# The select in three parts, and ScalarE moving an item's transposed probabilities out of PSUM in the step of their transposes

## The chip, the cores and the metric

The kernel runs on one core of a Trainium2 chip. The metric is the device time of one execution in microseconds, as the median of several runs. The engines are called PE (TensorE), DVE (VectorE), ACT (ScalarE), POOL (GpSimd) and SP (SyncE). Each works through a program of its own, and they meet at semaphores.

## The reference

An audio tower in fp32 on four sequences of 750 frames with 23 features. A context of five frames goes through a linear layer, a ReLU and a batch norm, which leaves 746 tokens of 128 channels per sequence. Four residual blocks follow, each on a layernorm of its input:

```
h = h + attention_0(layernorm(h))   # 8 heads, rotary, masked softmax
h = h + memory(layernorm(h))        # product keys: 8 heads x top 8 rows of a table of 16384,
                                    # gelu(x . down[row]) * softmax weight, times up[row], summed
h = h + attention_1(layernorm(h))   # conv over 3 tokens, q k v; 8 heads; softmax over the 16 best keys
h = h + experts(layernorm(h))       # top 2 of 8 experts' gates, hidden width 512 each
```

In attention 1 the scores of a query are kept only for its 16 highest keys: all others get the weight zero, and the softmax runs over the 16.

## The kernel before, in words

Tokens are laid out in 24 tiles of 125 rows, six to a sequence. An item of attention is one head of one tile, so each attention has 192 items. The memory layer handles one tile at a time.

The three layers overlap. All engines walk through the same written steps `k` from -10 to 200 (`for k in range(K_FIRST, K_END)`, L711, L1036, L1554). A step has up to three kinds of work: ticks of attention 0 (`tick0`), a piece of the memory layer, and from step 57 on one item `n = k - 57` of attention 1. Step 200 holds item 143. The last 48 items (144 to 191, `alone`) run in a loop of their own with another select (POOL subtracts instead), and the expert layer follows.

The memory layer needs for each tile 64 rows of the table per token. POOL issues 64 indirect DMAs (L1642), 16 for each of four chunks of a ring; before each chunk it waits until the ring's chunk has been released (`ring_free`, L1638, whose wait the profile writes as L1639). The pieces of a tile `g` are spread over steps: the ranking (`rank_step`, eight pieces, pieces 6 and 7 long on DVE), then ten pieces `u` from step `8g + 3` (`mix_steps`). In pieces 0, 1, 4 and 5 DVE makes the dot products of a chunk (L1364, 16 of them); in pieces 2, 3, 6 and 7 ACT scales the upper halves (L938, 16 of them); in pieces 3, 4, 7 and 8 PE sums them (L596); in piece 9 DVE adds the sum to the tokens (L1396), which releases the last chunk.

Attention 1 for item `n`, by engine:

- PE in its step `n` (`tick1`, L662): the scores of item n+1 (L449, L450) once DVE says that the score bank has been read, then `transposes` of item n-1 (L464), then `values` of item n-2 (L479). After them come the sums of the memory layer, the projections for the next sequence (L426, L533, L539) and the ranking matmuls. `transposes(n)` waits for two semaphores: `pt_ready` (L455), that ACT has moved item n-1 out of the two PSUM banks, and `p_ready` (L457), that DVE has made the probabilities of item n.
- ACT in its step `n`: `exp_all(n)` (L832), a piece of projection if there is one, `move(1, n - 2)` (L855, PSUM to SBUF), `copy_scores(n + 1)` (L827), the ranking copies and then the scaling of the memory layer (L938).
- DVE in its step `n`: `top16(n)`, a generator that is interleaved with the memory layer's pieces: a max of 8 (L1155), the negated maximum (L1159, which releases `exp_all`), a match_replace (L1161), a second max (L1165), a second match_replace (L1169), and the select (L1175), one scalar_tensor_tensor over 746 columns that keeps the exponentials where the scores were replaced. Between these are four `yield`s. At each of them the step's code (L1565 to L1567) runs the next piece of the memory work, and when that is at its end, the next piece of the ranking. What is left of both runs after the select.

So a step's order on every engine is the written one, and what a step costs is set by whichever wait ends last.

Of the kernel before, what the change touches and what calls it, by code (L numbers as in the profile page):

```python
# [7 lines left out]
ALU = mybir.AluOpType  # L8
# [5 lines left out]
T_REAL = T_IN - CONTEXT + 1  # L14
# [22 lines left out]
NEG = -1.0e30  # L37
# [18 lines left out]
SPLIT = 2 + 3 * 125  # L56
HALVES0 = ((0, SPLIT), (SPLIT, T_PAD))
PAIRS_SPLIT = 125


def audio_tower(nc, t):

    with ExitStack() as ctx:
# [3 lines left out]
        def sem(name):  # L67
            return ctx.enter_context(nc.semaphore(name))
# [74 lines left out]
        def s1_banks(n):  # L143
            return BANK_Y if alone(n) and n % 2 else 0
# [44 lines left out]
        p_ready = sem("p_ready")  # L189
# [112 lines left out]
        def ticks0(k):  # L302
            if k < K_TILE1:
                return range(SOLO + k - K_FIRST, SOLO + k - K_FIRST + 1)
            if k == K_TILE1:
                return TICKS_TILE1
            j, n, total = k - C_STEPS.start, len(C_STEPS), TICKS0 + 1 - TICKS_TILE1.stop
            return range(TICKS_TILE1.stop + total * j // n, TICKS_TILE1.stop + total * (j + 1) // n) if j < n else range(0)
# [15 lines left out]
        ITEMS1, D_ITEMS = TILES * B, TILES * (B - 1)  # L324
# [20 lines left out]
        def gating(n):  # L345
            return [GATES[n - D_ITEMS]] if n - D_ITEMS in GATES else []
# [445 lines left out]
        def _(act):  # L792
# [30 lines left out]
            def copy_scores(n):  # L823
                act.wait_ge(s_ready, 1)
                act.sem_inc(s_ready, -1)  # L825
                at_s = 512 * s1_banks(n)
                act.copy(s1[n % 2][:, 0:T_REAL], psum[0:ROWS, at_s:at_s + T_REAL]).then_inc(s_here, 1)  # L827
# [19 lines left out]
            def move(layer, n):  # L847
                act.wait_ge(t_ready, 1)
                act.sem_inc(t_ready, -1)
                if layer == 0:  # L850
                    w = ROWS * chunks0[n // H % TPB]
                    act.copy(pt[n % 2][:, 0:w], bank[BANK_PT][0:ROWS, 0:w]).then_inc(pt_ready, 1)
                else:
                    two = psum[0:ROWS, 512 * BANK_PT:512 * (BANK_PT + 2)].rearrange("p (a n) -> p a n", a=2)
                    act.copy(pt[n % 2].rearrange("p (a n) -> p a n", a=2),  # L855
                             two[:, :, 0:375]).then_inc(pt_ready, 1)
# [36 lines left out]
            def project_first(k):  # L893
                for b in project_step(k, 0):
                    root(TPB * b, TPB * (b + 1))
                for b in project_step(k, 1):
                    copy_turned(xTb, then=(xTb_ready,))

            def project_piece(k):
                for w in range(3):  # L900
                    for b in project_step(k, 2 + w):
                        project1(b, w)
# [41 lines left out]
            def mix_piece(k):  # L944
                for _, u in mix_steps(k):
                    if u in (2, 3, 6, 7):
                        yield from pk_up({2: 0, 3: 1, 6: 2, 7: 3}[u])
# [88 lines left out]
            for k in range(K_FIRST, K_END):  # L1036
                early, n = ticks0(k), k - A1_AT
                mix = mix_piece(k)
                project_first(k)
                if n < 0:  # L1040
                    project_piece(k)
                for j, m in enumerate(early):
                    tick0(m, k if j == 0 else None)
                    next(mix, None)
                if n >= 0:
                    exp_all(n)
                    project_piece(k)
                    between_items(n, BANK_Y, BANK_Y)
                    if n >= 2:
                        move(1, n - 2)  # L1050
                if n >= -1:
                    copy_scores(n + 1)
                if not early:
                    rank_piece(k)
                for _ in mix:
                    pass
                step_end(k)


            for n in range(D_ITEMS, ITEMS1 + 2):  # L1060
                if D_ITEMS < n <= ITEMS1:
                    exp_rest(n - 1)
                if n < ITEMS1:
                    exp_all_alone(n)
                    between_items(n, BANK_X, BANK_X)
                    for b, i, f in gating(n - 2):
                        gates(b, i, f, BANK_X)
                move(1, n - 2)
                if n + 1 < ITEMS1:
                    copy_scores(n + 1)  # L1070
            finish_copy()
# [26 lines left out]
        def _(dve):  # L1098
# [52 lines left out]
            def top16(n):  # L1151
                s_n, w_n, p_n = (a[:, 0:T_REAL] for a in (s1[n % 2][0:ROWS], w_b[n % 2], pr[n % 3]))
                top = m16[:, n % 2, :]
                scores_read(n)
                dve.max(top[:, 0:8], s_n).then_inc(top_self, 1)  # L1155
                yield
                dve.wait_ge(top_self, 1)
                dve.sem_inc(top_self, -1)
                dve.tensor_scalar(negmax[:, n % 3:n % 3 + 1], top[:, 0:1], -SCALE1, None,  # L1159
                                  ALU.mult).then_inc(s_max, 1)  # L1160
                dve.match_replace(w_n, top[:, 0:8], s_n, NEG).then_inc(top_self, 1)  # L1161
                yield
                dve.wait_ge(top_self, 1)
                dve.sem_inc(top_self, -1)
                dve.max(top[:, 8:16], w_n).then_inc(top_self, 1)  # L1165
                yield
                dve.wait_ge(top_self, 1)
                dve.sem_inc(top_self, -1)
                dve.match_replace(w_n, top[:, 8:16], w_n, NEG).then_inc(top_self, 1)  # L1169
                yield  # L1170
                dve.wait_ge(top_self, 1)
                dve.sem_inc(top_self, -1)
                dve.wait_ge(e_ready, 1)
                dve.sem_inc(e_ready, -1)
                dve.scalar_tensor_tensor(p_n, w_n, NEG, p_n, ALU.is_equal, ALU.mult).then_inc(p_ready, 1)  # L1175

            def top16_alone(n):
                s_n, w_n = s1[n % 2][:, 0:T_REAL], w_rest[n % 4]
# [32 lines left out]
            def rotate_part(b, j, bk):  # L1211
# [14 lines left out]
                elif f == 0:  # L1226
                    dve.tensor_tensor(QK[:, par, 1, 0:2], a[:, 0:2], c[:, 0:2], ALU.add)
                    settle(dve.tensor_tensor(packed(QK[:, par, 1, 2:KEYS0], PAIRS_SPLIT), seen(a[:, 2:], PAIRS_SPLIT),
                                             seen(c[:, 2:], PAIRS_SPLIT), ALU.add))
                else:  # L1230
                    n_pairs = PAIRS0 - PAIRS_SPLIT
                    settle(dve.tensor_tensor(packed(QK[:, par, 1, 2 + 2 * PAIRS_SPLIT:KEYS0], n_pairs), seen(a, n_pairs),
                                             seen(c, n_pairs), ALU.add))
# [199 lines left out]
            for s in range(Q_SLOTS):  # L1433
                ins = dve.memset(q_slot[s][:, :], 0.0)
# [3 lines left out]
            for j in range(2 * B):  # L1438
# [4 lines left out]
                ins = dve.bn_stats(stats[:, j, :], yT[:, at_y:at_y + HALF])  # L1443
# [110 lines left out]
            for k in range(K_FIRST, K_END):  # L1554
                early, n = ticks0(k), k - A1_AT
# [164 lines left out]
```

## Time and profile before

| | |
|---|---|
| median of 3 runs | 3035.96 us (3032.63 to 3040.48) |
| the profiled execution | 3035.7 us, its span 3033.9 us |
| granted TensorE clock, mean | 0.848 of full speed |
| PE busy | 2343.1 us, 77% |
| DVE busy | 2103.2 us, 69% |
| POOL busy | 1860.9 us, 61% |
| ACT busy | 1532.2 us, 51% |

Busy shares are means over stages with different limits. The page's table of 40 slices of the span (75.8 us each, one digit per slice in tenths) shows the stages: POOL stands at 7 from slice 13 to slice 31, falls to 2 and 3, and rises again in the last slices; DVE stands at 7 and 8 in the same stretch; PE is at 9 only in the expert layer at the end. The memory layer's first gather is issued at 129 us and the last at 2348.7 us. Attention 1 begins at 916 us, and its items alone begin at 2434 us.

How to read the rows further down: a timeline row gives the start, the duration, the engine, the line and the operation with its operands; in brackets stands how long the engine had been idle before it and what ended that. "issue" means that the engine waited for nothing that the profile shows, and DVEq, POOLq, PEq or ACTq with a line is a wait in the engine's own queue at that line.

### The profile page before, as it was taken

How to read it: one execution, taken by the hardware profiler on the slowest of the kernel's cores; microseconds unless marked ns; L12 is line 12 of the kernel's file. 1: busy time of each engine (PE TensorE's matmuls, PEld its weight loads, DVE VectorE, ACT ScalarE, POOL GpSimd, SP SyncE). 2: the span in 40 equal slices, each digit the busy share in tenths (PEclk: the TensorE clock that was granted, in tenths of full speed). 3: DMA queues.
4: the chain of work that ended last, by engine and by line, in shares of the span. 5: the costliest groups of instructions: out<-in, count | busy, mean ns of one | idle time of the engine just before them, and what ended most of it. 6: DMA issues, size and time to landing. Idle time of an engine off the chain costs nothing. (4 is left out here: it accounts for less than half of the span.)

```text
span 3033.9 us, 45032 instructions
## 1 busy us (share of the span) xinstructions
PE 2343.1 (77%) x11680; PEld 1602.0 (53%) x11680; DVE 2103.2 (69%) x8078; ACT 1532.2 (51%) x3268; POOL 1860.9 (61%) x1780
## 2 busy tenths in 40 slices
PE   5677787787867677786777677877776688889999
PEld 3445555565645455564565455655555466644444
DVE  3444535444568877787888878788876678867776
ACT  2334535445545544554554544554444466666665
POOL 0253546456767777777777777777777023346776
PEclk7788988797977788778877888878878889999999
DMA  3122223223323333333333333333333010000000
GB/s 67 32 82 56 82 65 87 62 74 93 96 84 103 100 99 102 100 99 100 100 99 100 100 100 101 102 98 99 100 99 101 2 59 3 1 1 4 7 4 7
DMA packets 91891, 217.82 MB, mean 72 GB/s; under 512 B 37665, under 2 KB 40892, under 8 KB 91398
## 3 DMA queue, kind: packets, MB, share of 16 engines
q0 software_dynamic: 73728, 201.42, 23.2%
q1 hardware_dynamic: 17503, 13.49, 1.8%
q8 instruction: 99, 1.62, 0.2%
q14 instruction: 139, 1.13, 0.1%
q10 hardware_dynamic: 422, 0.16, 0.0%
HBM read 210.35 MB, written 1.53 MB: 70 GB/s over the span
## 5 line engine op out<-in xcount | busy, mean ns | idle before, releaser
L1642 POOL DMA_INDIRECT arena<-in_tables,idx x1536 | 1543.8, 1005 | 805.3 <-issue 452.3
L479 PE MATMUL psum<-att,v_b 125*17 125x125 f32 x3392 | 528.3, 311 | 50.6 <-PEq L475 50.6
L464 PE MATMUL psum<-ident,att 125*125 125x125 f32 x1696 | 325.1, 328 | 281.4 <-PEq L458 280.6
L464 PEld LDWEIGHTS psum<-ident,att 125*125 125x125 f32 x1696 | 280.7, 231 | 371.4 <-issue 359.0
L938 ACT ACTIVATE arena<-arena,vals 125x128 f32<-125x128 f32 x1536 | 465.7, 391 | 10.6 <-ACTq L934 6.5
L479 PEld LDWEIGHTS psum<-att,v_b 125*17 125x17 f32 x3392 | 343.7, 110 | 170.0 <-issue 78.1
L1364 DVE CUSTOM_DVE_ANT_0 arena<-arena,xn 125x128 f32<-125x128 f32 x1536 | 340.8, 286 | 84.4 <-DMA arena<-in_tables,idx 81.0
L596 PE MATMUL psum<-arena,ident 125*125 125x128 f32 (+1 forms) x2624 | 385.9, 307 | 4.3 <-PEq L593 4.2
L596 PEld LDWEIGHTS psum<-arena,ident 125*125 125x125 f32 x2624 | 348.9, 199 | 45.6 <-issue 28.2
L832 ACT ACTIVATE att<-att,negmax 125x746 f32<-125x746 f32 x144 | 131.8, 915 | 468.5 <-ACTq L831 465.0
L449 PE MATMUL psum<-QK,q_slot 128*125 128x512 f32 x384 | 250.5, 739 | 138.7 <-PEq L447 138.7
L1140 DVE CUSTOM_DVE_ANT_0 att<-psum,stage 125x375 f32<-125x375 f32 (+3 forms) x192 | 100.6, 526 | 348.9 <-DVEq L1137 345.3
L1658 POOL TENSOR_TENSOR att<-att 128x500 f32<-128x500 f32 x192 | 238.3, 1245 | 109.5 <-POOLq L1657 109.1
L1617 DVE TENSOR_TENSOR att<-psum,arena 128x1000 f32<-128x1000 f32 x192 | 229.0, 1198 | 99.7 <-DVEq L1616 98.9
L1092 ACT ACTIVATE att<-att,cols 128x1000 f32<-128x1000 f32 x192 | 215.9, 1129 | 115.1 <-ACTq L1091 114.8
L820 ACT ACTIVATE att<-att,negmax 125x375 f32<-125x375 f32 (+3 forms) x192 | 113.0, 589 | 269.0 <-ACTq L819 267.4
L1652 POOL TENSOR_TENSOR att<-att,stage 125x746 f32<-125x746 f32 x48 | 78.6, 1637 | 249.7 <-POOLq L1650 249.7
L827 ACT COPY att<-psum 125x746 f32<-125x746 f32 x192 | 150.6, 784 | 124.7 <-ACTq L825 118.7
L774 PE MATMUL psum<-att,arena 128*128 128x500 f32 x384 | 194.1, 587 | 11.5 <-PEq L773 11.4
L759 PE MATMUL psum<-xT,arena 128*128 128x500 f32 x384 | 192.7, 585 | 0.0
L444 PE MATMUL psum<-QK,q_slot 128*125 128x375 f32 (+3 forms) x384 | 186.4, 572 | 0.0
L1155 DVE MAX8 m<-att 125x8 f32<-125x746 f32 x144 | 134.6, 934 | 72.6 <-DVEq L1146 71.8
(170 smaller groups left out, 3270.1 us busy)
## 6 DMA issues: line engine op xcount, KB each, us to landing
arena<-in_tables,idx POOLq DMA_INDIRECT x1536
q_slot<-QK SPq DMA_DIRECT2D x384, 7.8 KB
arena<-in_W SPq DMA_DIRECT2D x2, 2048.0 KB, 10.2
arena<-in_x SPq DMA_DIRECT2D x5, 186.5 KB
stage<-in_mask SPq DMA_DIRECT2D x1, 793.5 KB
pkwq<-in_pkwq SPq DMA_DIRECT2D x1, 512.0 KB, 13.2
pkkeys<-in_pkkeys SPq DMA_DIRECT2D x1, 512.0 KB, 13.6
out<-h_tok SPq DMA_DIRECT2D x2, 250.0 KB
```

What stands on the lines that cost most here:

```text
L449: pe.matmul(bank[at_bank][0:ROWS, :], lhsT, KT[:, 0:512], start=True, stop=True)
L464: ins = pe.transpose(dst, pr[n % 3][:, ROWS * c:ROWS * (c + 1)], ident[0:ROWS, 0:ROWS])
L479: ins = pe.matmul(bank[BANK_O][row:row + VW, column:column + ROWS], v_b[:, par, h, c, :], pt[n % 2][:, ROWS * c:ROWS * (c + 1)], start=(c ...
L596: ins = pe.matmul(sum_bank[:, 0:C * w], ident[0:ROWS, 0:ROWS], G[0:ROWS, c, r:r + w, C:2 * C] if w > 1 else G[0:ROWS, c, r, C:2 * C], star ...
L759: pe.matmul(bank[m % FF_RING][:, 0:GROUP], w1[:, m, :], xT[:, g * GROUP:(g + 1) * GROUP], start=True, stop=True).then_inc(z_ready, 1)
L774: pe.matmul(y_bank[g % 2][:, 0:GROUP], w2[:, m, :], g_sum[m % FF_RING], start=(m == 0), stop=(m == FCH - 1)).then_inc(chunk_done, 1)
L938: ins = act.activation(up, up, ACT.Copy, scale=vals[:, k:k + 1])
L1092: act.activation(zg[m % FF_RING], zg[m % FF_RING], ACT.Gelu, bias=col("b1", m)).then_inc(g_ready, 1)
L1364: ins = dve.tensor_tensor_reduce(down, down, xn2[:, g % 3, :], 1.0, 0.0, ALU.mult, ALU.add, xdot[:, k:k + 1])
L1617: dve.tensor_tensor(zg[m % FF_RING], bank[m % FF_RING][:, 0:GROUP].unsqueeze(1).to_broadcast([C, 2, GROUP]), gate[:, :, g * GROUP:(g + 1) ...
L1642: pool.indirect_dma_start(out=G[:, c, r, :], out_offset=None, in_=t["tables"], in_offset=bass.IndirectOffsetOnAxis(ap=idx[p][:, k:k + 1], ...
L1658: pool.tensor_tensor(g_sum[m % FF_RING], zg[m % FF_RING][:, 0, :], zg[m % FF_RING][:, 1, :], ALU.add).then_inc(gs_ready, 1)
```

## The change

Two edits. First, the select of `top16` is done in three instructions, over the columns 0 to 250, 250 to 500 and 500 to 746, with a `yield` after the first and after the second, so six `yield`s instead of four. Second, ACT's steps with `n >= 1` move item n-1 instead of item n-2, and do so behind `copy_scores(n + 1)` instead of in front of it. The loop of the items alone starts without a move (at item 144), as item 142 has been moved by then.

```
+THIRDS = ((0, 250), (250, 500), (500, T_REAL))
...
                     exp_all(n)
                     project_piece(k)
                     between_items(n, BANK_Y, BANK_Y)
-                    if n >= 2:
-                        move(1, n - 2)
                 if n >= -1:
                     copy_scores(n + 1)
+                if n >= 1:
+                    move(1, n - 1)
                 if not early:
                     rank_piece(k)
...
-                move(1, n - 2)
+                if D_ITEMS < n:
+                    move(1, n - 2)
...
                 dve.wait_ge(e_ready, 1)
                 dve.sem_inc(e_ready, -1)
-                dve.scalar_tensor_tensor(p_n, w_n, NEG, p_n, ALU.is_equal, ALU.mult).then_inc(p_ready, 1)
+                for j, (begin, end) in enumerate(THIRDS):
+                    if j:
+                        yield
+                    ins = dve.scalar_tensor_tensor(p_n[:, begin:end], w_n[:, begin:end], NEG, p_n[:, begin:end],
+                                                   ALU.is_equal, ALU.mult)
+                ins.then_inc(p_ready, 1)
```

## Rows read from the trace of the kernel before

**Rows 1.** Groups by line, 905 to 2350 us; busy us, mean ns | idle before
```profile
L1642 POOL DMA_INDIRECT arena<-in_tables,idx x1085 | 1109.8, 1023 | 335.3 <-issue 318.0 <-POOLq L1639 15.5 <-POOLq L1636 1.8
```

**Rows 2.** The gather's line over the whole span; ns min/median/max, first and last start
```profile
L1642 POOL DMA_INDIRECT arena<-in_tables,idx x1536: 940/946/2653, 129.2 to 2348.7; - x192
```

**Rows 3.** Timeline of POOL: the last long stop, and the longest after it
```profile
900.98 0.94 POOL L1642 DMA_INDIRECT arena<-in_tables,idx  x1 [6.75 <-POOLq L1639]
...
2010.58 0.95 POOL L1642 DMA_INDIRECT arena<-in_tables,idx  x1 [2.77 <-POOLq L1639]
```

**Rows 4.** Waits of DVE and POOL, 905 to 2350 us: total us, times, longest
```profile
DVE arena L1364 <- DMA arena<-in_tables,idx: 71.1, 21, 6.2
...
POOL arena L1642 <- POOLq L1639: 15.5, 37, 2.8
```

**Rows 5.** Timeline of DVE: its waits for a gather around 1850 to 2139 us
```profile
1839.44 0.29 DVE L1364 CUSTOM_DVE_ANT_0 arena<-arena,xn 125x128 f32<-125x128 f32 x1 [3.92 <-DMA arena<-in_tables,idx]
...
2139.20 0.29 DVE L1364 CUSTOM_DVE_ANT_0 arena<-arena,xn 125x128 f32<-125x128 f32 x1 [0.41 <-DMA arena<-in_tables,idx]
```

**Rows 6.** Timeline of POOL and DVE, 1802 to 1817 us: gathers beside the select
```profile
1802.65 0.18 DVE L1377 SCALAR_TENSOR_TENSOR gl<-gl,xdot 125x32 f32<-125x32 f32 x1
1802.74 0.68 DVE L1274 TENSOR_TENSOR pair_s<-s 125x512 f32<-125x512 f32 x1
...
1803.35 0.93 DVE L1175 SCALAR_TENSOR_TENSOR att<-att 125x746 f32<-125x746 f32 x1
1803.52 1.58 POOL L1642 DMA_INDIRECT arena<-in_tables,idx  x1 [0.30 <-issue]
...
1814.12 1.29 DVE L1315 TENSOR_TENSOR onehot<-onehot,i8f 125x512 f32<-125x512 f32 x2
1814.42 2.65 POOL L1642 DMA_INDIRECT arena<-in_tables,idx  x1 [0.30 <-issue]
1815.32 0.93 DVE L1175 SCALAR_TENSOR_TENSOR att<-att 125x746 f32<-125x746 f32 x1
1816.16 1.22 DVE L1321 TENSOR_REDUCE r_ij<-onehot 125x128 f32<-125x1024 f32 x1
```

**Rows 7.** Timeline of POOL and DVE at 1561 us: two tensor_tensors in a row
```profile
1561.38 1.27 DVE L1306 TENSOR_TENSOR onehot<-iota,pos_ij 125x512 f32<-125x512 f32 x2
1561.41 2.06 POOL L1642 DMA_INDIRECT arena<-in_tables,idx  x1 [0.30 <-issue]
```

**Rows 8.** Timeline behind the last gather, 2351 to 2385 us
```profile
2351.41 0.29 DVE L1364 CUSTOM_DVE_ANT_0 arena<-arena,xn 125x128 f32<-125x128 f32 x1 [9.90 <-DMA arena<-in_tables,idx]
...
2369.31 0.89 PE L464 MATMUL psum<-ident,att 125*125 125x125 f32 x6 [3.10 <-PEq L458]
2369.58 4.79 ACT L938 ACTIVATE arena<-arena,vals 125x128 f32<-125x128 f32 x16
...
2372.23 4.67 PE L596 MATMUL psum<-arena,ident 125*125 125x128 f32 x32
...
2380.13 3.76 PE L596 MATMUL psum<-arena,ident 125*125 125x128 f32 x32
...
2384.14 0.29 DVE L1396 TENSOR_TENSOR h_tok<-h_tok,psum 125x128 f32<-125x128 f32 x1 [7.87 <-DVEq L1393]
```

**Rows 9.** The same timeline, 2393 to 2435 us
```profile
2393.95 1.59 PE L464 MATMUL psum<-ident,att 125*125 125x125 f32 x6 [4.86 <-PEq L458]
...
2398.09 0.86 PE L426 MATMUL psum<-ident,stage 125*128 125x125 f32 x6
...
2400.39 0.67 DVE L1245 TENSOR_SCALAR stage<-stage,cols 128x750 f32<-128x750 f32 x1 [3.19 <-DVEq L1243]
...
2416.29 0.94 DVE L1155 MAX8 m<-att 125x8 f32<-125x746 f32 x1 [1.96 <-DVEq L1146]
...
2423.84 0.94 DVE L1155 MAX8 m<-att 125x8 f32<-125x746 f32 x1 [1.78 <-DVEq L1146]
...
2434.11 0.94 DVE L1181 MAX8 m<-att 125x8 f32<-125x746 f32 x1 [4.70 <-DVEq L1146]
```

## The prediction, made before the changed kernel was run

> **What bounds the kernel now.** I read the page's 40 slices first. Both edits live in the steps of attention 1 that overlap the memory layer, 916 to 2434 us, so the question is what sets the pace there. DVE looks busiest, but the second view, the groups by line, says otherwise: in the 1445 us from 905 to 2350 us POOL issues 1085 gathers [rows 1]. Busy and idle before them make 1109.8 + 335.3 = 1445.1 us, all of the stretch, and the idle time is nearly all "issue", the 0.30 us that stands ahead of every gather. POOL thus never rests: the last long stop for a free ring chunk is the one of 6.75 us that ends at 900.98 us [rows 3]. The third view, the waits, confirms it from the other side: 21 times DVE waits for a gather to land, 71.1 us in all, while POOL's own waits for the ring are 15.5 us in 37 pieces [rows 4]. A piece of 0.30 us is the normal spacing, so only 15.5 - 37 x 0.30 = 4.4 us are real, mostly the 2.77 us stop at 2010 us [rows 3].
>
> POOL is the bound until its last gather at 2348.69 us [rows 2]. DVE then waits 9.90 us for that chunk [rows 8], and from 2351.4 us to the items alone at 2434.11 us [rows 9] no gather is outstanding: there the chain between DVE, PE and ACT sets the end. I call this stretch the drain. Behind it the items alone and the experts follow with unchanged work, so whatever moves 2434.11 moves the end by as much.
>
> The fourth view, the timelines of POOL and DVE side by side, shows what a gather costs. The median is 0.946 us [rows 2], the mean in the stretch 1.023 [rows 1]: 1085 x 0.077 = about 83 us of excess. It has one cause. A gather issued at 1803.52 took 1.58 and ended at 1805.10; the select that ran beside it ended at 1804.28, so the gather ended 0.82 after the select [rows 6]. The gather at 1814.42 started inside two tensor_tensors with the select right behind them, and ended at 1817.07, again 0.82 after the select's end at 1816.25 [rows 6]. I find the same 0.81 to 0.82 at every long gather next to a DVE operation with two SBUF inputs; a max, match_replace or find_index beside a gather costs it nothing. The price in this pattern is an extra 0.63 us at 1803.52 and 1.70 us at 1814.42.
>
> **The change part by part.**
>
> Split, DVE time. A scalar_tensor_tensor of 746 columns lasts 0.93 us and one of 32 columns 0.18 [rows 6]: 1.05 ns a column and about 0.15 fixed, of which about 0.09 overlaps the next instruction (the select starts at 1803.35, its follower 0.84 later). A third of 250 columns lasts 0.41 and takes 0.32 of the engine. Three take 0.97 instead of 0.84: +0.13 us an item. In the bounded stretch the 71.1 us of gather waits [rows 4] cover 136 x 0.13 = 18 us; uncovered it would be those 18. In the drain some 8 items pay it, 1 us, contained in the walk below.
>
> Split, what goes between the thirds. The two new yields put something there only if memory or ranking work is left. Going through the eight kinds of steps: where the ranking is at piece 6, the cast and eight small maxes come between thirds 1 and 2 and a small subtract between 2 and 3; at piece 7 it is the reduce, then the index computation. In the other six kinds nothing is left, and the three thirds stand directly behind each other.
>
> Split, POOL. This is the term on the bound. If POOL cannot enter between two adjacent two-input operations, adjacent thirds are one block of 1.06 us instead of 0.93. The rows say it cannot: at 1561.41 a gather started with the first of two tensor_tensors, each about 0.68, and ended 0.82 after the second [rows 7], and at 1814.42 it waited past one such boundary and past that to the select [rows 6] (the same 2.65 in 16 of 16 tiles of the stretch). So:
> - Six kinds of steps, 103 items in the stretch, of which 76 delay a gather: 76 x 0.13 = +9.9 us.
> - Piece 6, 16 items, excess before 0.53 on average (0.63 at 1803.52): the tensor_tensor of 0.68 plus one third blocks less long. POOL asked about 0.31 after the select began, where the first third is just over, so most of it goes; two lone thirds can hit again for about 0.1. -0.4 x 16 = -6.4 us.
> - Piece 7, 16 items: the block now ends 0.52 earlier (0.93 - 0.41), and the second third, behind the reduce of 1.22 [rows 6], falls on the next gather for about 0.2: -0.32 x 16 = -5.1 us.
> Sum -1.6 us. The bounds are wide, as where gathers fall against selects can shift: each of six kinds can go by about 0.3 us either way in 17 tiles, which makes +-12 us together.
>
> The Trainium skill, SBUF — State Buffer, section "SBUF: two separate sides", says that DVE and GpSimd share a port pair as an exclusive lock held for the whole instruction, and the loser fully blocks. The trace agrees about the blocking (0.82 us behind the select's end); by the same rule a lock ends with its instruction, so POOL would get in between thirds, which is rival A below.
>
> Move, PE. Before, `transposes(n-1)` waits at `pt_ready` for a move that ACT makes only behind `exp_all(n)`, so PE stands idle: 3.10 us at 2369.31, 4.86 at 2393.95 [rows 8, 9], with values, sums and projections queued behind. After, that move was made one ACT step earlier and the transposes run right behind the scores. Under the POOL bound this gains nothing but slack. In that slack the 4.4 us of ring stops lie, each behind a sequence's projection; I take 4.0 of them as gone (bounds 0 and 4.4).
>
> Move, ACT. It now waits for the transposes of its own step, ahead of the scaling of the memory layer. Queued behind it are the ranking copies, L938 and the next `exp_all`. PE needs 0.89 to 1.59 us for them, by the clock [rows 8, 9], so ACT comes up to that much later. ACT is half idle; DVE asks for `exp_all` only at the select. Taken at 0, covered by the gather waits; the price without cover is a rival.
>
> The drain, walked with the durations of the rows. (a) Item 137: the transposes run behind the scores instead of at 2369.31, so the first sums (L596) start when ACT's scaling allows, about 2368.4 instead of 2372.23. The second sums need the scaling that ends at 2374.4 [rows 8] and PE free: the next item's scores, transposes and values are through at 2375.9, so they start there instead of at 2380.13. DVE's wait of 7.87 shrinks by 4.2 us. (b) Item 139: the turn at 2398.09 stands behind transposes that waited 4.86 [rows 9]; without it the turned tokens are copied before DVE is ready for the convolution, and its 3.19 wait [rows 9] goes. (c) Items 142 to 144: DVE waits 1.96, 1.78 and 4.70 for copied scores [rows 9]. PE is busy with projections here and stays so; ACT copies scores before it moves, which saves some 0.8, and PE starts earlier. I get item 142 8.9 us earlier than before, item 143 9.5 and item 144 9.3, with the thirds paid. Bounds: -4.2 (only a) to -12 (half of c's waits gone as well). I take -9.3, since a and b are waits whose releaser is named.
>
> Sum: 3035.7 (the profiled execution, 0.3 below the median) - 9.3 - 4.0 - 1.6 = 3020.8 us.
>
> **The rivals.**
>
> A, POOL enters between the thirds. Then no gather waits longer than one third. The excess of the selects in the six kinds, 36 us over 103 items when each long gather is set against the select beside it (103 x 0.35, between nothing and the 0.63 of [rows 6]), falls by two thirds, -24, and the +9.9 is not paid: 3020.8 - 24 - 9.9 = 2987 us. For it: in the rows every block was made of different tiles' work, and the thirds are one tile's. By the rule of the Trainium skill above (SBUF — State Buffer, "SBUF: two separate sides") it would be the outcome. Against it: the two tensor_tensors that one gather sat out [rows 7], and the 16 cases.
>
> B, slower: DVE takes over as the pace. The place is ACT's wait ahead of L938 in the four scaling steps of a tile. Up to 0.9 us each plus 8 x 0.13 make 4.6 us a tile, against 71.1 / 17 = 4.2 us of cover. It decides where DVE has no gather wait, such as from 1840 to 2139 us [rows 5], 3.5 tiles, and in a like stretch after the first projection, 3 tiles: 6.5 x 4.6 = +30 us as ring stops, with no ring stop gained, and the drain's gain: 3035.7 + 30 - 9 = 3057. Against it: ACT is idle half of the time, and PE catches up.
>
> C, no difference: the drain gives only (a), and the gathers fall unluckily by some 5 us beyond the +9.9 with nothing gained at pieces 6 and 7, or by phase: 3035.7 - 4.2 + 5 = 3036. For it: phases are not mine to compute. Against: b's releaser is clear.
>
> **How the numbers follow.** Forecast 0.62 (own range 3006 to 3033), A 0.08, B 0.12, C 0.18. About 0.3% or 9 us is what a measurement tells from no change: faster means under 3026.9. Of the forecast case about seven in ten lie below that, 0.44, with A 0.52, and a little of C's: faster 0.55. Slower is B with a little of C: 0.14. Same 0.31. The range reaches to C's upper half and part of B, and leaves A out: 3000 to 3042.
>
> **What would show it.** In the changed kernel's groups by line, L1175's successor has three times the count at about 0.41 us each. PE's wait at the transposes, after 2350 us, falls to near nothing, L1396's wait of 7.87 shows about 3.7, the convolution's 3.19 is gone, and the first item alone starts some 9 us closer to the last gather's end. The last gather starts at about 2343. In each tile the gather of 2.65 us is one of about 2.13. Wrong: gathers that end 0.82 after the first of three adjacent thirds (A); POOL stops of several us in each tile with gather waits of DVE gone (B); a last gather at 2350 or later with the mean of a gather at 1.03 or above (C).

## The result and the profile after

The changed kernel takes 2992.68 us (median of 4 runs, 2990.96 to 3003.11) against 3034.51 us for the kernel before, measured beside it: a ratio of 0.9866 [0.9839, 0.9893], so 42 us faster. The forecast was 3020.8 us and its range began at 3000. The direction was right; size and main reason were not. The profiled execution took 2992.0 us, with a span of 2990.2 us and a mean granted clock of 0.866 (before 0.848).

The gathers first: the line over the whole span, the group from 905 us to the last gather, and the waits from 905 to 2320 us. They answer to [rows 1, 2, 4].

```profile
L1650 POOL DMA_INDIRECT arena<-in_tables,idx x1536: 940/946/2140, 129.9 to 2311.9; - x192
...
L1650 POOL DMA_INDIRECT arena<-in_tables,idx x1086 | 1075.7, 991 | 332.7 <-issue 319.3 <-POOLq L1647 11.3 <-POOLq L1644 2.1
...
POOL arena L1650 <- issue: 319.3, 1044, 1.5
...
DVE arena L1372 <- DMA arena<-in_tables,idx: 81.6, 22, 9.8
```

The median gather is the same 946 ns, the mean has fallen from 1023 to 991 ns, and the longest from 2653 to 2140 ns. The last gather starts at 2311.9 instead of 2348.7 us. POOL is still the bound: almost all its idle time is issue. DVE waits for gathers as long as before: the 81.6 us hold the wait of 9.8 us behind the last gather, which the 71.1 us of [rows 4] do not. Without it they are 71.8 us, so DVE did not take over as the pace.

Where the 43.7 us between the two profiled spans went, read off the two traces. "Excess" is the sum, over the gathers behind 905 us, of what each took beyond 0.946 us. It is added up from durations rounded to 0.01 us; with unrounded ones each total below is 0.5 to 0.9 us smaller, and the differences are the same within 0.5 us.

| part | before | after | difference | forecast |
|---|---|---|---|---|
| excess of the gathers | 84.9 | 49.9 | -35.0 | -1.6 |
| POOL's stops for the ring behind the long one at about 900 us, beyond the 0.30 spacing | 4.8 | 1.8 | -3.0 | -4.0 |
| first item of attention 1, start | 916.1 | 917.5 | +1.4 | 0 |
| last gather to the items alone | 85.4 | 81.3 | -4.2 | -9.3 |
| items alone to the end | 599.8 | 597.0 | -2.8 | 0 |

The excess is what was missed. The excess is sorted by the operation that runs on DVE when POOL asks. POOL's request is put 0.14 us behind the recorded start of the gather, an estimate: an undelayed gather of 0.946 us less the 0.82 us leaves 0.13. The selects' part fell from 42.7 us (87 gathers) to 19.5 us: 7.4 where three thirds stand together, 12.1 at thirds between ranking work. The ranking's products' part fell from 27.3 to 15.7 us in 16 gathers.

Timelines after: a step in which three adjacent thirds stand alone, then the products' step of a tile. Columns as in [rows 6].

```profile
1802.30 1.07 DVE L1181 SCALAR_TENSOR_TENSOR att<-att 125x250 f32<-125x250 f32 x3 [0.26 <-DVEq L1177]
...
1802.52 1.03 POOL L1650 DMA_INDIRECT arena<-in_tables,idx  x1 [0.30 <-issue]
...
1793.17 1.29 DVE L1323 TENSOR_TENSOR onehot<-onehot,i8f 125x512 f32<-125x512 f32 x2
...
1794.37 0.42 DVE L1181 SCALAR_TENSOR_TENSOR att<-att 125x250 f32<-125x250 f32 x1
1794.70 1.22 DVE L1329 TENSOR_REDUCE r_ij<-onehot 125x128 f32<-125x1024 f32 x1
1795.83 0.41 DVE L1181 SCALAR_TENSOR_TENSOR att<-att 125x250 f32<-125x250 f32 x1
...
1793.47 2.13 POOL L1650 DMA_INDIRECT arena<-in_tables,idx  x1 [0.30 <-issue]
1795.91 1.29 POOL L1650 DMA_INDIRECT arena<-in_tables,idx  x1 [0.30 <-issue]
```

The first gather ends at 1803.55. Minus the 0.82 us known from before that is 1802.73, the end of the *first* third (1802.30 + 0.41): POOL was let in while the second third stood ready behind it. The gather at 1793.47 ends at 1795.60, which is 0.82 behind 1794.78, the end of the third. It waited past the boundary of the two products and past the one behind them. In 16 of 16 tiles the gather that meets the products ends only behind the third: in 11 POOL asks in the first product and the gather takes 2.12 to 2.14 us, in 5 it asks in the second and takes 1.48 to 1.49. So POOL enters between adjacent two-input operations in one place and not in the other.

### The profile page after: what moved, and what is told of

It reads as the page before. It is cut to its first block and busy times, and to the rows that moved or that the text cites. A ratio compares the mean times of both kernels' runs of the same rounds, so it can differ in the third digit from the quotient of the medians.

```text
span 2990.2 us, 45320 instructions
## 1 busy us (share of the span) xinstructions
PE 2261.9 (76%) x11680; PEld 1578.8 (53%) x11680; DVE 2115.4 (71%) x8366; ACT 1533.7 (51%) x3268; POOL 1825.6 (61%) x1780
## 3 DMA queue, kind: packets, MB, share of 16 engines
q8 instruction: 99, 1.62, 0.2%
## 5 line engine op out<-in xcount | busy, mean ns | idle before, releaser
L1650 POOL DMA_INDIRECT arena<-in_tables,idx x1536 | 1508.6, 982 | 803.8 <-issue 453.9
L481 PE MATMUL psum<-att,v_b 125*17 125x125 f32 x3392 | 469.5, 287 | 64.5 <-PEq L477 64.5
L451 PE MATMUL psum<-QK,q_slot 128*125 128x512 f32 x384 | 265.2, 779 | 280.4 <-PEq L449 280.3
L1372 DVE CUSTOM_DVE_ANT_0 arena<-arena,xn 125x128 f32<-125x128 f32 x1536 | 340.8, 288 | 85.0 <-DMA arena<-in_tables,idx 81.6
L481 PEld LDWEIGHTS psum<-att,v_b 125*17 125x17 f32 x3392 | 316.3, 102 | 160.1 <-issue 88.0
L598 PE MATMUL psum<-arena,ident 125*125 125x128 f32 (+1 forms) x2624 | 375.9, 302 | 6.0 <-PEq L595 5.8
L598 PEld LDWEIGHTS psum<-arena,ident 125*125 125x125 f32 x2624 | 339.0, 193 | 43.8 <-issue 26.5
L1143 DVE CUSTOM_DVE_ANT_0 att<-psum,stage 125x375 f32<-125x375 f32 (+3 forms) x192 | 100.8, 526 | 349.1 <-DVEq L1140 343.6
L466 PE MATMUL psum<-ident,att 125*125 125x125 f32 x1696 | 300.0, 311 | 57.1 <-PEq L460 56.1
L451 PEld LDWEIGHTS psum<-QK,q_slot 128*125 128x125 f32 x384 | 69.4, 226 | 302.2 <-issue 298.4
L776 PE MATMUL psum<-att,arena 128*128 128x500 f32 x384 | 193.2, 585 | 11.5 <-PEq L775 11.4
```

Of the source, the lines that this page charges most:

```text
L451: pe.matmul(bank[at_bank][0:ROWS, :], lhsT, KT[:, 0:512], start=True, stop=True)
L466: ins = pe.transpose(dst, pr[n % 3][:, ROWS * c:ROWS * (c + 1)], ident[0:ROWS, 0:ROWS])
L481: ins = pe.matmul(bank[BANK_O][row:row + VW, column:column + ROWS], v_b[:, par, h, c, :], pt[n % 2][:, ROWS * c:ROWS * (c + 1)], start=(c ...
L598: ins = pe.matmul(sum_bank[:, 0:C * w], ident[0:ROWS, 0:ROWS], G[0:ROWS, c, r:r + w, C:2 * C] if w > 1 else G[0:ROWS, c, r, C:2 * C], star ...
L776: pe.matmul(y_bank[g % 2][:, 0:GROUP], w2[:, m, :], g_sum[m % FF_RING], start=(m == 0), stop=(m == FCH - 1)).then_inc(chunk_done, 1)
L1372: ins = dve.tensor_tensor_reduce(down, down, xn2[:, g % 3, :], 1.0, 0.0, ALU.mult, ALU.add, xdot[:, k:k + 1])
```

## Experiments

Times are medians; ratios are to the kernel before, run beside it on the same chip. In the diffs `-` is the changed kernel unless another is named.

**Each edit alone.** The thirds without the earlier move:

```
+                    if n >= 2:
+                        move(1, n - 2)
                 if n >= -1:
                     copy_scores(n + 1)
-                if n >= 1:
-                    move(1, n - 1)
...
-                if D_ITEMS < n:
-                    move(1, n - 2)
+                move(1, n - 2)
```

> The kernel before with the select in thirds (and its two yields); ScalarE's move stays where it was. Theory L (POOL's gather gets the shared port between two thirds, so a gather waits for the end of one third, 0.41 us, and not of the whole select): the excess of the gathers from 905 to 2350 us falls from 80.6 to about 45 us as in the changed kernel, the last gather is issued at about 2315 and the time is 3034.5 - 35 = about 2999 to 3002. Rival M (the move gives most of it, by rearranging when the selects fall): excess stays near 80 and the time is 3025 to 3035.

Measured: 3004.2 us, 0.9897 [0.9879, 0.9914].

The earlier move without the thirds:

```
-                for j, (begin, end) in enumerate(THIRDS):
...
+                dve.scalar_tensor_tensor(p_n, w_n, NEG, p_n, ALU.is_equal, ALU.mult).then_inc(p_ready, 1)
```

> The changed kernel with the select again in one instruction and four yields; only ScalarE's move is made in the step of the transposes. Theory L: the excess of the gathers stays near 80 us, the drain behind the last gather is 4 us shorter, and the ring stops shrink by 2 to 4: about 3026 to 3030. Rival M: excess near 45 and a time of about 2995 to 3000.

Measured: 3022.5 us, 0.9953 [0.9939, 0.9968], some 4 us below the 3026 to 3030 expected.

The traces, read like the table above:

| kernel | excess | stops | last gather | from it to the items alone |
|---|---|---|---|---|
| before | 84.9 | 4.8 | 2348.7 | 85.4 |
| thirds alone | 45.0 | 11.6 | 2314.3 | 86.5 |
| move alone | 74.4 | 0.4 | 2338.0 | 81.3 |
| both | 49.9 | 1.8 | 2311.9 | 81.3 |

The thirds take 40 us of excess away and pay 6.8 us of it back as stops, such as this one, which both edits together don't have (timeline of POOL, thirds alone):

```profile
1485.97 0.95 POOL L1649 DMA_INDIRECT arena<-in_tables,idx  x1 [3.22 <-POOLq L1646]
```

The move takes the stops and 4.1 us of the drain. It also shows 10.5 us less excess, with selects delayed 76 times instead of 87. No operation of DVE or POOL was changed there, so I take this as a shift of where the gathers fall against the selects; no run isolates it.

The two edits also meet in DVE's slack. These are its waits from 905 us to the last gather: two of the kernel before, then one of the changed kernel, one with the thirds alone and one with the move alone.

```profile
DVE s L1262 <- DVEq L1258: 23.1, 16, 3.2
DVE h_tok L1396 <- DVEq L1393: 17.0, 14, 4.8
...
DVE h_tok L1404 <- DVEq L1401: 3.6, 1, 3.6
...
DVE arena L1371 <- DMA arena<-in_tables,idx: 34.9, 14, 6.5
...
DVE arena L1367 <- DMA arena<-in_tables,idx: 100.8, 24, 9.9
```

The earlier move shortens two waits of DVE for PE, the ranking's scores (23.1 us, afterwards 0.5) and the memory layer's sums (17.0, afterwards 3.6). Alone it turns them into waits for gathers, 100.8 us instead of 71.1. The thirds alone use up such waits, 34.9 us are left, and then stops for the ring appear. Together they leave 71.8.

**Do the yields between the thirds matter?**

```
-                for j, (begin, end) in enumerate(THIRDS):
-                    if j:
-                        yield
+                for begin, end in THIRDS:
```

> The changed kernel without the two yields: the three thirds always stand directly behind each other. Theory L: nearly the same gain, 2992 to 2998, as gathers get in between adjacent thirds, and each long gather beside a select ends 0.82 us after the end of one third. Rival Y (it is the ranking's work between the thirds that lets POOL in): gathers end 0.82 us after the third third, the excess is 80 us or more and the time 3027 to 3037.

Measured: 2992.3 us, 0.9849 [0.9832, 0.9866], not set apart from the change itself. Excess 44.9, stops 3.6, last gather 2309.8. In the products' step the five two-input operations now stand in a row:

```profile
1792.72 1.28 DVE L1321 TENSOR_TENSOR onehot<-onehot,i8f 125x512 f32<-125x512 f32 x2
1793.92 1.06 DVE L1179 SCALAR_TENSOR_TENSOR att<-att 125x250 f32<-125x250 f32 x3
...
1793.03 2.77 POOL L1648 DMA_INDIRECT arena<-in_tables,idx  x1 [0.30 <-issue]
```

The gather ends 0.82 behind the *third* third, past four boundaries. This is so in 9 of 16 tiles; in the other 7 POOL asks in the second product, and the gather takes 2.14 us. There too it ends 0.82 behind the third third, so in 16 of 16 tiles none of the boundaries between the thirds lets it in.

**Sixths instead of thirds** (`SIXTHS = ((0, 125), (125, 250), ...)`, no yields).

> The changed kernel with the select in six parts directly behind each other, no yields. Theory L (the wait of a gather ends with the part it meets): a lone gather waits at most 0.28 us, the excess falls from 45 to about 35 us, DVE pays 3 x 0.07 us more an item, which its waits for gathers cover; ring stops grow a little, 5 us: 2986 to 2994, against 2992 with thirds. Rival P (the gain of the thirds is where gathers and selects happen to fall): no order, anything from 2990 to 3025.

Measured: 2999.26 us, 0.9868 [0.9851, 0.9884], not the 2986 to 2994 expected. Delays at lone selects fall from 7.7 to 2.7 us, but the products' steps grow from 24.9 to 32.0 us, and the stops from 3.6 to 7.9. The last gather is 4.5 us later than with thirds. By the ratios alone the difference is not resolved. The products' step of one tile, with seven boundaries:

```profile
1795.46 1.28 DVE L1321 TENSOR_TENSOR onehot<-onehot,i8f 125x512 f32<-125x512 f32 x2
1795.76 3.00 POOL L1648 DMA_INDIRECT arena<-in_tables,idx  x1 [0.30 <-issue]
1796.66 1.27 DVE L1179 SCALAR_TENSOR_TENSOR att<-att 125x125 f32<-125x125 f32 x6
```

The gather ends 0.82 behind the last sixth (1797.93), in 16 of 16 tiles. So cutting finer helps where a select stands alone and not in a dense run.

**A spacer between two-input operations.** One column, one input, behind the pair sums, between the two one-hot operations, between the two products and behind them; no yields:

```
+            def space(i):
+                dve.tensor_scalar(spaced[:, i:i + 1], iota8[0:ROWS, 0:1], 1.0, None, ALU.mult)
...
+                    if c:
+                        space(2)
                     oh = onehot[:, c, :, :].rearrange("p (h k) i -> p h k i", h=H)
```

> Thirds without yields, and a one-column tensor_scalar of DVE behind each long tensor_tensor of the ranking (L1306, L1315, L1274 of the kernel before), so that no two operations with two SBUF inputs stand directly behind each other there. Theory L: POOL's gather of 2.1 us in each tile becomes one or two of 1.3 to 1.5; the excess falls by 0.5 to 1 us a tile, 8 to 17 us in all: 2976 to 2986. Rival K (something other than adjacency keeps POOL out in these blocks): the gathers of 2.1 us stay and the time is that of the thirds without yields, 2990 to 2995.

Measured: 2982.67 us, 0.9817 [0.98, 0.9833]. Excess 27.5, stops 10.1, last gather 2298.5; the products' steps cost 4.9 us, and no gather takes 2.0 us or more. Timeline with spacers:

```profile
1785.32 0.68 DVE L1330 TENSOR_TENSOR onehot<-onehot,i8f 125x512 f32<-125x512 f32 x1
1785.91 0.14 DVE L1281 TENSOR_SCALAR spaced<-iota 125x1 f32<-125x1 f32 x1
1785.98 0.68 DVE L1330 TENSOR_TENSOR onehot<-onehot,i8f 125x512 f32<-125x512 f32 x1
1786.58 0.14 DVE L1281 TENSOR_SCALAR spaced<-iota 125x1 f32<-125x1 f32 x1
1786.64 1.06 DVE L1180 SCALAR_TENSOR_TENSOR att<-att 125x250 f32<-125x250 f32 x3
...
1786.20 1.27 POOL L1658 DMA_INDIRECT arena<-in_tables,idx  x1 [0.30 <-issue]
```

The gather ends at 1787.47, 0.82 behind 1786.65, the end of the second product: let in at the spacer. In 16 of 16 tiles the gather that meets a product is let in at that product's end. Of the 17.4 us that the spacers take off the excess, 6.5 come back as stops for the ring; the last gather is 11.3 us earlier than with the thirds without yields.

**Spacers with the select in one piece** (`dve.scalar_tensor_tensor(p_n, w_n, NEG, p_n, ...)`).

> The select whole again, ScalarE's move changed, and the spacers. Theory L with adjacency: the gathers of 2.65 us become ones that end with one of the three operations, about 1.3 to 1.7 us; excess 74 - 17 = about 57 us, time 3022 - 14 = about 3008. Rival K2 (the spacers help only where thirds follow): 3018 to 3024.

Measured: 3000.12 us, 0.9888 [0.9869, 0.9907], 8 us below the 3008 expected. Excess 54.9: the products' steps cost 4.2 us, the selects 43.0 as before the change. So the two remedies act on different steps, and neither replaces the other.

**The output's copy earlier.** The drain gave 4.2 us, not 9.3, and the trace after names a wait that my walk did not have: PE's values waited for the bank that ACT's copy L863 frees, behind an exponential. Here that copy runs one ACT step earlier (no yields):

```
-                    finish_copy()
+                    if alone(n) or n - EASY1["copy"] >= D_ITEMS - H:
+                        finish_copy()
...
+                for _ in at1(n + 1, "copy"):
+                    if n >= 0 and n + 1 - EASY1["copy"] < D_ITEMS - H:
+                        finish_copy()
```

> Thirds without yields, and ScalarE copies the finished output bank (which frees it for PE) one step earlier, behind the move. Theory O (in the drain PE's values at item 138 waited 2.4 us for this bank, which is what kept my step (a) from its gain): from the last gather to DVE's last add of the memory layer 31.5 us instead of 34.7, and from it to the items alone 77.5 to 79 instead of 81.1; the rest unchanged, 2988 to 2990. Rival: other waits take its place and the drain stays at 81 us.

Measured: 2987.76 us, 0.984 [0.982, 0.9859]. From the last gather to the sum of step (a), 30.6 us instead of 34.7; to the items alone 76.1 instead of 81.1. The ratio alone does not set it apart from the kernel without yields; the trace does. DVE with the early copy:

```profile
2340.68 0.29 DVE L1406 TENSOR_TENSOR h_tok<-h_tok,psum 125x128 f32<-125x128 f32 x1 [2.09 <-DVEq L1403]
```

**Both together: spacers and the early copy.**

> Both kernels that helped, put together: thirds without yields, the one-column spacers, and the output bank copied one step earlier. The gain of the spacers lies under the gathers and that of the bank's copy behind the last one, so they should add: 2982.7 - 4.5 = about 2978 (2973 to 2983). Rival: one eats the other, 2982 or more.

Measured: 2978.01 us (2971.05 to 2979.58), 0.981 [0.9793, 0.9827]: the fastest median of all, 14.7 us under the changed kernel's. It is not set apart from the spacers alone.

**When is POOL let in? Four kernels without the reference's work.** In each, POOL gathers without end, while DVE runs series of 40 blocks of two-input operations. First ten series of different operations, sizes and waits:

> None of the reference's work: POOL issues 992 gathers while DVE runs ten series of 40 blocks, each block two or three operations with two SBUF inputs directly behind each other and a max of varied width in front. Read is 0.82 us before the end of each delayed gather, against the ends inside the block. Theory L1 (what lets POOL in is a scalar_tensor_tensor followed by a scalar_tensor_tensor): series 1, 2, 4 and 8 release at inner ends, the tensor_tensor series 3, 5, 6, 7 only at the block's end. Rival L2 (it is the flat access pattern: broadcast operands keep the port): flat tensor_tensors (3, 5) release inside, the broadcast ones (6, 7) do not. Rival L3 (a wait on a semaphore between two operations keeps POOL out, as it gives DVE's next one time to be ready): series 2 does not release inside and series 1 does. In series 10 a one-column tensor_scalar stands between two tensor_tensors: if it releases, POOL enters at the first one's end.

Measured: in each series a waiting gather is let in at the end of the operation it met, also between adjacent ones: three thirds 6, 12 and 8 times at the end of the first, second and last; three tensor_tensors alike. A lone pair of products in plain or broadcast form lets it in too. The theory that the kind of the operation decides fell.

Then the kernel's very forms, operands and in-place writes:

> None of the reference's work: gathers against seven series of blocks in the very forms of the kernel: 1 the one-hot pair with uint32 input, 2 the 4-D product pair in place, 3 the 4-D product, two waits, a select of 746 columns, 4 the pair sums and a third, 5 a third, the 64-column subtraction and a third, 6 a third, the uint32 index computation and a third, 7 a flat in-place pair. Theory F (a form decides): some series release only at the block's end, 1 to 4 most likely. Rival G (forms do not matter, as in the first series): all release at inner ends, and what keeps POOL out in the kernel is something else that runs beside it.

Measured: the same again, but for the very first gather of the kernel, which sat out one boundary. The products' form let POOL in at the end of the first operation 19 times and of the second 17 times; products followed by a whole select, 30 of 30 at the products' end.

Then a max of 746 columns directly ahead of the block, without a wait between:

> None of the reference's work: gathers against blocks that, unlike in the first series, have a max of 746 columns directly in front of them with no wait between, as the ranking's tensor_tensors have in the kernel. Series: 1 two tensor_tensors, 2 three thirds, 3 two tensor_tensors and a select of 746, 4 two tensor_tensors with a one-column tensor_scalar between, 5 the first again but with a wait directly in front of the block. Theory Q (when DVE comes to the block from a running instruction, its next ones are already in line and the port isn't let go between them): 1, 2 and 3 release only at the block's end, 4 at the inner end too, 5 as in the first series at the inner end. Rival R (adjacency in front does not matter): all five release at inner ends.

Measured: the same. Two tensor_tensors: 12 requests in the first, all let in at its end, 19 in the second. So work ahead, by itself, was not it.

All these series had in common that DVE stopped for a semaphore at most 2.14 us before the boundary. The last kernel has three series in which DVE never stops, and one (match_replace, two tensor_tensors) with a stop:

> None of the reference's work: gathers against blocks in a stream without stops: each wait of DVE is on an operation two rounds earlier, so it never stands and its next instructions are ready well ahead. Series: 1 a max and two tensor_tensors, 2 a max and three thirds, 3 a match_replace directly in front of two tensor_tensors (with a stop each round), 4 a max, two tensor_tensors and three thirds. Theory Q2 (what keeps POOL out is that DVE's follower is ready when the operation ends, which needs more of a lead than in the earlier series): 1, 2 and 4 release only at the block's end, 3 at inner ends. Rival R2 (a lead makes no difference): all release at inner ends, and why POOL is kept out in the ranking's blocks of the full kernel stays open.

Measured, with the boundary at the end of the operation in which POOL asked:

| series | let in there | kept out |
|---|---|---|
| max, two tensor_tensors, no stop | 0 | 15 of 15 |
| max, three thirds, no stop (asked in the second) | 0 | 21 of 21 |
| match_replace, two tensor_tensors, with a stop | 16 of 16 | 0 |
| max, two tensor_tensors, three thirds, no stop | 40 of 40 | 0 |

Timeline of the second of them:

```profile
96.75 0.40 DVE L119 SCALAR_TENSOR_TENSOR w<-a,b 125x250 f32<-125x250 f32 x1
97.07 0.41 DVE L120 SCALAR_TENSOR_TENSOR w<-a,b 125x250 f32<-125x250 f32 x1
97.25 1.37 POOL L62 DMA_INDIRECT G<-in_tables,idx  x1 [0.30 <-issue]
97.40 0.41 DVE L121 SCALAR_TENSOR_TENSOR w<-a,b 125x246 f32<-125x246 f32 x1
```

The gather ends at 98.62, 0.82 behind the last third at 97.81, though the second third ended at 97.48. The kernel's behaviour is there in isolation. The fourth series, expected to keep POOL out like the first, did not.

With that I went through the ten traces of the whole kernel again, those of before and after among them, and sorted each boundary between adjacent two-input operations that a waiting gather reached by how long DVE had run since it last stood idle (any gap over 0.03 us). Counted are gathers behind 905 us that were delayed by 0.03 us or more, and operations with two SBUF inputs:

| DVE's run up to the boundary | let in | kept out |
|---|---|---|
| under 2.5 us | 381 | 2 |
| 2.5 to 3.4 us | 19 | 7 |
| over 3.4 us | 8 | 419 |

This was found after the fact, over 836 boundaries, and the edges at 2.5 and 3.4 us are read from these same boundaries. A lone select stands behind a short wait of DVE's (the 0.26 at 1802.30) and is open; the products' step stands 4.9 to 6.6 us into an unbroken run and is closed. The length of the run can't be the cause itself, since the fourth streamed series lets POOL in at 40 of 40 boundaries without a stop for 112 us. What state of the two engines it stands for stays open.

## Why the prediction was right or wrong

**What bounds the kernel: right.** POOL never rests up to its last gather, each us of excess is a us of the end, and excess comes from two-input operations of DVE with the 0.82 us behind their end. Both profiles and all eight variants of the kernel are in line with this.

**Split, DVE time: right in size, not in what covers it.** A third was put at 0.41 us and three at 0.97 of the engine:

```profile
L1181 DVE SCALAR_TENSOR_TENSOR att<-att x432: 399/414/465, 928.3 to 2388.6; 125x250 f32<-125x250 f32 x144
```

The three take 1.07 with the last one's 0.09 of overlap, 0.99 us of the engine on the median against 0.85 for the whole select, so +0.14. I let the waits for gathers cover this. They did not shrink in the change itself (71.8 against 71.1 us); what made room was the earlier move, which shortened DVE's waits for PE. With the thirds alone the waits for gathers fell to 34.9 us, and 6.8 us of stops came out.

**Split, POOL: the step that failed.** I took three adjacent thirds as one block of 1.06 us, +9.9 us. They are three blocks: the 36 us of delay at lone selects became 7.4, which is -28.6. That term alone is off by 38.5 us, more than the whole miss of 28.8; the other misses partly cancel it. The evidence was real but all of one kind: the four cases like [rows 7] and the 16 like the second gather of [rows 6] stand 2.8 to 6.5 us into a run of DVE's. The trace of before also held the opposite, and I had not looked for it. It has 5 gathers that met the pair sums (L1274) with a whole select directly behind, all 5 let in between. One of them:

```profile
1890.26 0.69 DVE L1274 TENSOR_TENSOR pair_s<-s 125x512 f32<-125x512 f32 x1
1890.41 1.36 POOL L1642 DMA_INDIRECT arena<-in_tables,idx  x1 [0.30 <-issue]
...
1890.87 0.93 DVE L1175 SCALAR_TENSOR_TENSOR att<-att 125x746 f32<-125x746 f32 x1
```

The gather ends at 1891.77, 0.82 behind the pair sums' end at 1890.95; had it sat out the select it would have ended at 1892.62. Five rows of one kind against 20 of the other were a reason to give rival A more than 0.08.

**Piece 7: right, in part by luck. Piece 6: wrong.** In the products' step the gather fell from 2.65 to the 2.13 us forecast in 11 of 16 tiles; in the other 5 POOL happened to ask one product later, which took off 3.2 us more. The second third cost the next gather 0.34 (1795.91 1.29) where 0.2 was said. Together that is -6.4 us against -5.1. In piece 6 the pair sums and selects cost 8.6 us before and 9.1 after, where -6.4 was forecast. The first third costs little, as forecast (the gather at 1782.51 takes 1.05 us), but behind the cast and the maxes the second third and the small subtract form a closed block, which I had put at 0.1. Timeline of after:

```profile
1783.82 0.41 DVE L1181 SCALAR_TENSOR_TENSOR att<-att 125x250 f32<-125x250 f32 x1
1783.87 1.31 POOL L1650 DMA_INDIRECT arena<-in_tables,idx  x1 [0.30 <-issue]
1784.14 0.22 DVE L1296 TENSOR_TENSOR w_pk<-best 125x64 f32<-125x64 f32 x1
```

The gather ends at 1785.18, 0.82 behind the subtract's end at 1784.36. Pieces 6 and 7 with all the rest outside the lone selects gave -6.4 us; -11.5 was forecast for the two pieces.

**Ring stops: right,** -3.0 against -4.0, and the move alone leaves 0.4. In the prediction they were a gain of the move only; that the thirds alone would add 6.8 was not in it.

**Drain: right on (b), wrong on (a).** Forecast -9.3, measured -4.2. For (a), -4.2 was forecast at DVE's sum and -0.7 measured. PE after:

```profile
2336.42 0.82 PE L466 MATMUL psum<-ident,att 125*125 125x125 f32 x6
2339.61 1.45 PE L481 MATMUL psum<-att,v_b 125*17 125x125 f32 x12 [2.38 <-PEq L477]
2340.99 5.40 PE L598 MATMUL psum<-arena,ident 125*125 125x128 f32 x32
```

The transposes run behind the scores as forecast, but the values then wait 2.38 us for the output's bank. ACT frees it with its copy at 2338.98, behind the scaling and `exp_all`:

```profile
2338.18 0.92 ACT L834 ACTIVATE att<-att,negmax 125x746 f32<-125x746 f32 x1
2338.98 0.37 ACT L863 COPY o_sb<-psum 128x250 f32<-128x250 f32 x1
```

I had followed `pt_ready` and not the next semaphore down PE's queue. The sums behind it also began at the lower of the clock's two levels, 1.2 GHz up to about 2344.4 us and 2.4 GHz from there, a mean of 0.68, and took 5.40 us. Before the fall PE had been busy for 1.62 of 4.00 us, with the wait of 2.38 in them. The [rows 8] ones took 3.76 at full clock, and with the early copy 3.73. The windows of after show it (columns: length, busy us and count of PE, PEld, DVE, ACT, POOL, then the granted clock, DMA share and GB/s):

```profile
2336.00:2340.00 4.00, 1.62 (x13) 1.38 (x12) 2.63 (x6) 3.65 (x11) 0.00 (x0) 1.00 0.00 0
2341.00:2346.20 5.20, 5.20 (x33) 5.20 (x33) 0.00 (x0) 0.17 (x1) 0.00 (x0) 0.68 0.00 0
```

(b) held: the convolution's wait of 3.19 [rows 9] is 0.21. (c) was -1 us on the last two items, with waits of 1.76, 1.11 and 4.14 for 1.96, 1.78 and 4.70. DVE after:

```profile
2346.63 0.29 DVE L1404 TENSOR_TENSOR h_tok<-h_tok,psum 125x128 f32<-125x128 f32 x1 [6.32 <-DVEq L1401]
...
2360.32 0.67 DVE L1253 TENSOR_SCALAR stage<-stage,cols 128x750 f32<-128x750 f32 x1 [0.21 <-DVEq L1251]
...
2376.30 0.94 DVE L1158 MAX8 m<-att 125x8 f32<-125x746 f32 x1 [1.76 <-DVEq L1149]
...
2383.32 0.94 DVE L1158 MAX8 m<-att 125x8 f32<-125x746 f32 x1 [1.11 <-DVEq L1149]
...
2393.17 0.94 DVE L1189 MAX8 m<-att 125x8 f32<-125x746 f32 x1 [4.14 <-DVEq L1149]
```

**The rivals.** A (2987 us) was the nearest; its -24 for the lone selects measured -28.6. Its mechanism holds only there, as the ranking's blocks stay closed, and its number also carried the -9.3 of the drain and the -11.5 of pieces 6 and 7, each some 5 us too much. B did not come: ACT's extra wait never made DVE the pace, and with the move the stops fell. C did not come; its sum leaves out the +9.9 that its own text names, and with it comes to 3046 and not 3036, outside the range.

By the rule of the Trainium skill, SBUF — State Buffer, "SBUF: two separate sides", the lock is held for the whole instruction and so falls free between two. The traces agree at lone selects and in every series with a stop. They disagree in the ranking's steps and in two streamed series, where POOL stays out over up to seven boundaries (the sixths); there the measurement decides.

The 2.8 us behind the items alone are no effect of the change as far as the traces go: the same stretch takes 596.2 to 602.8 us in the eight variants, whose work there is the same.

## What to carry to other kernels

Where indirect gathers are the bound, the sum of their time over the shortest one is the quantity to read: cut DVE's two-input operations into pieces where they stand alone, and put a tiny one-input operation between those that follow one another in a dense run. Before calling a boundary closed or open, list every place in the trace where it is crossed, not the one where it hurts most, and ask what differs between the places. When a wait goes, follow that engine's queue to its next semaphore, since whoever frees that one is the new wait.

## What the runs showed of the hardware

- A waiting gather enters between adjacent two-input DVE operations if DVE had run for under 2.5 us since it last stood idle (381 of 383), and almost never after more than 3.4 us (8 of 427). In isolation, without a stop of DVE's, it was kept out 36 of 36 times in two series and let in 40 of 40 times in a third.
- A one-column tensor_scalar of 0.14 us (0.07 of the engine) opens the boundary wherever it was tried, and no gather behind 905 us then took 2.0 us or more.
- Cutting a select of 746 columns in three costs DVE 0.14 us and took 40 us of delay off the gathers when done alone.
